# Windowed attention of the third layer: where the output bias is added

**Profile.** How to read it: one execution, slowest core, us unless ns; L and a number is a source line. 1 busy time by engine, 2 the same in 40 slices (tenths; PEclk the granted TensorE clock), 3 DMA queues, 4 the chain that set the end, 5 groups by cost and what they waited for, 6 DMA issues and landing times. The chain is left out here.

```text
span 1429.5 us, 29632 instructions
## 1 busy us (share of the span) xinstructions
PE 1119.8 (78%) x10456; PEld 789.9 (55%) x10464; DVE 1149.3 (80%) x2206; ACT 653.6 (46%) x1165; POOL 662.3 (46%) x578
## 2 busy tenths in 40 slices
PE   5877989999799888797777777777777776789770
PEld 3734665667599877554444444444444444577660
DVE  4767665755465699599999999999999997576994
ACT  4243434343254402265656555655555554103771
POOL 2033233335546561245655555555655655236244
PEclk9889999999899999999999999999999997788995
DMA  4090100010266400000000000000000000004882
GB/s 140 1 251 27 32 2 3 2 31 21 75 182 193 137 28 1 1 1 1 1 0 0 0 0 0 0 0 0 0 0 0 0 0 0 7 1 124 235 243 77
DMA packets 83654, 64.98 MB, mean 45 GB/s; under 512 B 14217, under 2 KB 74018, under 8 KB 83298
## 3 DMA queue, kind: packets, MB, share of 16 engines
q1 hardware_dynamic: 63138, 46.86, 11.4%
q0 software_dynamic: 4096, 8.40, 2.0%
q10 hardware_dynamic: 16320, 8.40, 1.9%
HBM read 43.70 MB, written 22.28 MB: 46 GB/s over the span
## 5 line engine op out<-in xcount | busy, mean ns | idle before, releaser
L1087 POOL TENSOR_TENSOR ta_ex<-ta_ex,ta_left 128x1024 f32<-128x1024 f32 x128 | 301.5, 2356 | 259.5 <-DVE ta_left L1136 259.5
L966 PE MATMUL ta_ps_t<-consts,ta_ex 128*128 128x128 f32 x1024 | 142.2, 283 | 151.3 <-POOL ta_ex L1087 148.1
L916 PE MATMUL ta_ps_s<-ta_kT,ta_qz 128*128 (+1 forms) x512 | 247.6, 607 | 0.4 <-ACT ta_ex L1018 0.4
L966 PEld LDWEIGHTS ta_ps_t<-consts,ta_ex 128*128 128x128 f32 x1024 | 112.5, 143 | 238.2 <-POOL ta_ex L1087 213.2
L1120 DVE MAX8 ta_top<-ta_ps_s 128x8 f32<-128x1024 f32 x128 | 157.0, 1227 | 4.5 <-PE ta_ps_s L916 4.5
L1126 DVE MATCH_REPLACE8 ta_left<-ta_etop,ta_ex 128x1024 f32<-128x1024 f32 x128 | 155.9, 1218 | 0.0
L1131 DVE MAX8 ta_second<-ta_left 128x8 f32<-128x1024 f32 x128 | 155.9, 1218 | 0.0
L1136 DVE MATCH_REPLACE8 ta_left<-ta_second,ta_left 128x1024 f32<-128x1024 f32 x128 | 155.9, 1218 | 0.0
L1018 ACT ACTIVATE ta_ex<-ta_ps_s,ta_ntop 128x1024 f32<-128x1024 f32 x128 | 140.3, 1096 | 0.0
L916 PEld LDWEIGHTS ta_ps_s<-ta_kT,ta_qz 128*128 128x128 f32 x512 | 89.3, 194 | 69.9 <-issue 66.3
L3217 ACT ACTIVATE l1h_score<-l1h_work 128x2048 f32<-128x2048 f32 (+1 forms) x40 | 68.5, 1712 | 106.7 <-PE l1h_work L2995 106.7
(11 more groups left out here) (699 smaller groups left out, 2499.8 us busy)
## 6 DMA issues: line engine op xcount, KB each, us to landing
l1f_arena<-in_L_ffn_W_dram SPq DMA_DIRECT2D x46, 256.0 KB
l3e_packed<-l3f_packed SPq DMA_DIRECT2D x64, 160.0 KB, 3.2
l3f_rows<-l1f_zero SPq DMA_DIRECT2D x2, 2048.0 KB, 13.3
l3e_x<-l3f_rows SPq DMA_DIRECT2D x16, 256.0 KB, 3.6
l3e_outs<-l3e_y ACTq DMA_DIRECT2D x32, 128.0 KB, 3.2
l1f_rows<-l1f_zero SPq DMA_DIRECT2D x2, 1472.0 KB
l1f_arena<-l1f_rows SPq DMA_DIRECT2D x46, 64.0 KB
l1e_outs<-l1e_y ACTq DMA_DIRECT2D x46, 64.0 KB
```

The costliest lines, as they stand in the source:

```text
L916: ins = pe.matmul(ps_s[:, i % 2, half * BANK:(half + 1) * BANK], qz[:, odd, h, :], kT[:, bass.ds(at.key0[i // PAIR] + half * BANK, BANK)], ...
L966: ins = pe.transpose(ps_t[:, j * P:(j + 1) * P], ex[:, i % 4, j * P:(j + 1) * P], m.ident)
L1087: pool.tensor_tensor(ex[:, i % 4, :], ex[:, i % 4, :], left[:, i % 4, :], ALU.subtract).then_inc(kept, 1)
```

**Starting point.**

| what | value |
|---|---|
| time, median of 3 runs (lowest to highest) | 1431.0 us (1430.06 to 1431.95) |
| the profiled execution: span | 1429.5 us |
| busy over the whole span: PE, DVE, ACT, POOL | 1119.8, 1149.3, 653.6, 662.3 us |
| 520 to 585 us: PE, DVE, ACT, POOL busy | 53.59, 52.53, 13.54, 13.20 us |
| 520 to 585 us: granted TensorE clock | 0.94 of full speed |
| `sums(1)` on PE, start | 542.51 us |
| `outputs(0)` on PE: first transpose, then projection; next work (`sums(2)`) | 550.51, 555.20; 558.61 us |
| `outputs(1)` on PE: first transpose, then projection; next work (`spin`) | 577.14, 580.99; 582.87 us |
| ACT's wait for POOL's `rate(1)`, until 535.84 us | 5.3 us |
| first DVE work of the next stage, released by PE's queue | 585.07 us |

**Task.**

```python
def _L2_attn_ref(x, w_qkv, w_proj, b_proj):
    H, W, DIM = 8, 64, 128
    x = jnp.roll(x, -W // 2, axis=1)
    xw = x.reshape(B * nw, W, C)
    qkv = (xw @ w_qkv.T).reshape(B * nw, W, 3, H, C // H)
    q, k, v = (qkv[:, :, 0], qkv[:, :, 1], qkv[:, :, 2])
    attn = jax.nn.softmax(jnp.einsum('bwhd,bwgd->bwhg', q, k) * SCALE, axis=-1)
    out = jnp.einsum('bwhg,bwgd->bwhd', attn, v)
    out = out.transpose(0, 2, 1, 3).reshape(B * nw, W, C)
    out = out @ w_proj.T + b_proj
    return jnp.roll(out.reshape(B, nw * W, C)[:, :N], W // 2, axis=1)
...
h = h + _L2_attn_ref(_layernorm(h, axis=-1), L2_attn_w_qkv, L2_attn_w_proj, L2_attn_b_proj)
h = h + _L2_ffn_ref(_layernorm(h, axis=-1), ...)
```

**Patch.** The bias becomes one row of 128 numbers instead of a copy in each of the 128 partitions. In `outputs`, ahead of the four projections of each half, PE multiplies a row of 128 ones by that row, repeated four times, into the half's bank of 128 x 512 accumulators, and the four projections accumulate onto it. `offset` and its semaphore are gone, and `add` waits for the projection alone.

```diff
-        b_proj = sb("b_proj", [P, D])
+        b_proj = sb("b_proj", [1, D])
...
-            sp.dma_start(b_proj[:, :], row(w["L2_attn_b_proj"]).broadcast_to([P, D])).then_inc(bias_in, 16)
+            sp.dma_start(b_proj[:, :], row(w["L2_attn_b_proj"])).then_inc(bias_in, 16)
...
-            def offset(b):
-                hh = m.h[:, b * CH:(b + 1) * CH, :]
-                pool.wait_ge(h_turned, 2 * b + 2)
-                pool.wait_ge(var_ready, b + 1)
-                pool.tensor_tensor(hh, hh, b_proj[:, :].unsqueeze(1).broadcast_to([P, CH, D]), ALU.add).then_inc(biased, 1)
...
-            pool.wait_ge(bias_in, 16)
-            offset(0)
             rate(1)
             pool.wait_ge(qkv_in, 16)
             pool.wait_ge(qk_ready, 12)
             for t in range(2):
                 out, q, k = operands(3, t)
                 pool.tensor_tensor(out, q, k, ALU.mult).then_inc(qk_pool, 1)
-            offset(1)
...
+                pe.wait_ge(bias_in, 16)
                 pe.wait_ge(yT_in, b + 1)
                 for half in range(2):
+                    pe.matmul(ps_y[:, half, :].rearrange("p (t d) -> p t d", t=4), m.one[0:1, :],
+                              b_proj[:, :].unsqueeze(1).broadcast_to([1, 4, D]), start=True, stop=False)
                     for t in range(4):
                         n = 4 * half + t
-                        ins = pe.matmul(ps_y[:, half, t * P:(t + 1) * P], yT[:, n * P:(n + 1) * P], m.wproj2[:, :], start=True, stop=True)
+                        ins = pe.matmul(ps_y[:, half, t * P:(t + 1) * P], yT[:, n * P:(n + 1) * P], m.wproj2[:, :], start=False, stop=(t == 3))
                     ins.then_inc(out_ready, 1)
...
             def add(b):
-                dve.wait_ge(biased, b + 1)
                 for half in range(2):
```

More of the change, by code:

```diff
@@ L2204, in l1_experts_l2_attn @@
         h_step = sem("h_step")
-        centred, wqkv_out, wqkv_in, biased = (sem(x) for x in ("centred", "wqkv_out", "wqkv_in", "biased"))
+        centred, wqkv_out, wqkv_in = (sem(x) for x in ("centred", "wqkv_out", "wqkv_in"))
         ln_step, var_ready, rstd_ready, h_turned, hT_in = (sem(x) for x in ("ln_step", "var_ready", "rstd_ready", "h_turned", "hT_in"))
```

**Effect.** Slower: a run takes 0.64% more time than it did.

The changed kernel takes 1436.8 us (median of 5 runs, 1434.39 to 1441.97) against 1431.0 us. The two medians lie 5.8 us apart (0.41%); the ratio measured between the runs of the two kernels is 1.0064, with a 95% interval of 1.0046 to 1.0082, which is about 9 us. Either way the kernel is slower: its fastest execution, 1434.39 us, lies above the slowest of the kernel before, 1431.95 us. The profiled execution has a span of 1438.8 us, against 1429.5 us.

What follows compares the result with a forecast made beforehand. DVE and PE were taken to bound the stage in turn; the third sums starting 1.4 us sooner and the second output call paying 1.8 us gave +0.4 us, so 1431.4 us, range 1429.4 to 1433.6 us.

Steps and rivals of the forecast that it cites:

- DVE gets back 1.84 and 1.98 us once POOL no longer adds beside it: DVE's two subtractions of the maximum: from 2.26 and 2.40 us to 0.42 us each with POOL quiet.
- The first of these gains reaches TensorE, and the first output call gets shorter by 0.84 us: First output call on PE: begins 1.84 us sooner; from first transpose to projection 0.84 us less than 4.69 us.
- Two products of 512 columns cost 1.83 us a call: Bias products on PE in each output call: 0.92 us per product, 1.83 us more per call.
- What follows on TensorE keeps its length: PE's work behind the two output calls, the sums and the last spin: forecast change 0 us.
- The strongest way to a slower kernel: First output call ends 1.83 us late, third sums start 1.3 us late: 1434.2 us; slower by over 0.2% had chance 0.09.

**Why the prediction was wrong.**

The main cause of the loss: the bias product has a single row, and with such products in the two output calls TensorE's clock stayed at 1.2 GHz for about 10.2 us in each of them, where before it was low for 3.4 us in the first and not at all in the second. (An output call regroups and projects one sequence's output. The stage below is the time from DVE's first subtraction of the row maximum to its first work of the next stage.) With the product made of 128 rows instead of one, the identity times the bias held in all partitions, with the same columns and order, the stage took 62.06 us instead of 71.18 (before 61.86), and the kernel's time was 0.9998 of the kernel before (0.998 to 1.0016) instead of 1.0064 (1.0046 to 1.0082).

1. *DVE gets back 1.84 and 1.98 us once POOL no longer adds beside it.* Right: the two subtractions fell from 2.26 and 2.40 us to 0.43 and 0.42 us. The page "SBUF — State Buffer" of the Trainium skill says, under "Terms", that DVE and GpSimd arbitrate for a shared port pair and that "the loser fully blocks". The trace agrees: POOL's adds ended at 525.19 and 551.49 us, and the slow subtractions, which had begun beside them, 0.28 us later.

2. *The first of these gains reaches TensorE, and the first output call gets shorter by 0.84 us.* Right: the call began 1.78 us sooner after the stage's start, and its transposes took 0.76 us less. With POOL's adds gone and no bias product in their place the kernel took 0.9973 of its time before (0.9962 to 0.9985), so this gain is worth about 0.27%.

3. *Two products of 512 columns cost 1.83 us a call.* This step failed: the term was sized from products of 128 rows at the full clock, and the clock was taken for a constant. With one row the piece from the call's first product to the work behind it grew by 3.84 us in the first call and by 5.29 us in the second. In the second call the two products took 1.30 and 2.01 us from start to start, and the four ordinary projections behind each took 2.08 us instead of 1.05. With products of 128 rows the same two pieces grew by 1.83 and 1.70 us (the first with the clock low for 3.4 us in both kernels), and every other piece of TensorE's timeline came within 0.2 us of the forecast, so the rest of the sum stood.

4. *What follows on TensorE keeps its length.* This failed with it. The sums over the keys behind the first call took 9.03 us instead of 7.31, and the work behind the second one whose result nobody reads 3.62 us instead of 1.89, which delays the next stage since that stage waits for TensorE's queue. Together the last two steps are 3.84 + 5.29 + 1.73 + 1.72 = 12.58 us where 3.66 us was forecast, 8.92 us too little. The clock accounts for nearly all of that: the lower level lasted about 20.4 us in the two calls together against 3.4 us before, and half of the 17 us difference, what half a clock loses, is 8.5 us, an estimate.

5. *The strongest way to a slower kernel is that DVE's gain does not reach TensorE.* It was not that; the gain arrived. The terms of this rival add up to 1434.1 us, not to the 1434.2 that was written, and the range ended below it, at 1433.6 us. The time, 1436.8 us, lay above both.

The warning stood in the trace of before: in its first output call the granted clock fell to 0.50 for 3.4 us, just where the products were to go. TensorE there does short pieces of work, transposes of 1.16 and 1.09 us and then the projection, with gaps of 0.69, 1.57 and 0.86 us ahead of them. I read the mean of the stretch, 0.94, and not that place.

What the one-row products were seen to do is to keep the clock low for longer; whether they also bring the fall is not settled. Of six output calls without such a product, in three kernels, three had the lower level, each for 3.4 us. Of six with it, in three traces, all had it, and in the changed kernel the fall began only 0.6 to 0.8 us behind the start of the first product. It lasted 10.2 us in both calls of the changed kernel, and again in both when that kernel was run a second time, with a stage of 71.15 us and 1.0081 times the time of the kernel before (1.0051 to 1.0112).

That POOL's missing adds are not needed for the loss was shown by putting the one-row products into the kernel before with the adds kept: 1.0047 times as long (1.0033 to 1.0062), where the products' own 3.66 us would make 1.0026. That run lost less than I had expected, 7.2 us of stage instead of 12, as the clock was low for 6.8 and 3.4 us only. Over all executions the one-row products cost there 0.47%, but in the changed kernel about 0.9%, an estimate from its 1.0064 against the 0.9973 without any bias product. Why the loss was nearly twice as large with the adds gone stays open.

The page "TensorE: Matmul & The Clock Gate" of the Trainium skill says, under "What's actually happening", that a monitor sets the clock "based on how busy the PE has been recently". Here the records show PE busy for 2.00 of 2.00 us in stretches at 0.50, in the kernel before (556 to 558 us) and in the changed one (554 to 556 us): the busy time of the records does not tell the clock. Why the clock stayed low so long with the one-row products, whether by the rows alone or also by what is in them (a row of ones before, the identity with 128 rows), stays open; numbers of rows between 1 and 128 were not tried.

**What to carry to other kernels.**

A bias as a one-row product looks cheap on TensorE by its columns, yet here four of them, 3.7 us of work at the full clock, cost 12.6 us on TensorE's timeline: price it by the granted clock of the stretches around it. Where such a product is wanted on the path, the same sum with 128 rows (identity times the bias held in all partitions) has the same columns, and in the one trace taken it left the clock as it was before, 3.4 us low in the first call. Even then the whole gain of freeing POOL and DVE, 0.27%, went into the products that took over the work (0.9998 of the time before, against 0.9973 without them): here TensorE ends the stage, and the work moved onto it was paid in full.

**What the runs showed of the hardware.**

- A one-row product of 512 float32 columns took 1.02 to 1.05 us at the full clock, one of 128 rows 0.86 to 0.94 us: fewer rows save no time. The Trainium skill's page "TensorE: Matmul & The Clock Gate", under "Why this matters for your kernels", states the same of 32 rows; no run here has 32.
- The clock fell in calls without a one-row product as well (3.4 us at the lower level in the first call of the kernel before and of the kernel with 128 rows, and in the second call of the kernel without the bias). With one-row products in the call the lower level lasted 3.4 to 10.2 us.
- In the kernel before, four of DVE's reductions of 128 x 1024 took 4.59 us beside POOL's products (from 544.29 us) and 4.59 us with POOL idle (from 559.80 us), while the subtraction, which reads two tiles from SBUF, was held for nearly 2 us by POOL's add.
